# Layers 2 and 3 of a four-layer image kernel: index copies on VectorE, corner sums in PSUM, preparation of one image dealt over the sampling of the image before

## The diff under test

GpSimd no longer copies the index lists: VectorE copies a whole list together with the weights (`next_chunk`), into one of two buffers, at tap 5 of the chunk before. The first two of the three sums of a tile go to a PSUM bank (`acc`), the third reads PSUM and writes SBUF. To free that bank, the column convolution and the offset convolution share a bank, the gate and the table tiles another. L and T of image p+1 now both run during the sampling of image p, over its 72 taps: three matmuls of L behind each tap, then the group norm in three parts, then T at five taps a chunk, with the 13 index steps dealt over three taps. Steps that fall behind the last tap are done in the first taps of the next pass. One pass without sampling comes first, which does L and T of image 0. The body of a pass is unrolled over its 8 chunks, `xn2` and `xn` have two buffers each, and the clearing of buffers and the loads of constants share a block with the work. The functions `gate_tap`, `column_tap` and `table_unit` hold the matmuls of the old `gate_taps`, `column_taps` and `chunk` one at a time.

```diff
-    FIRST = 20
     NCLEAR = -(-E // RING)
     TAB_DMA = 8 * 16
+    LU = GT + K7
+    L_PE, L_ROWS, L_GATE, L_UPDATE = {}, {}, {}, {}
+    for i in range(NCH):
+        for j in range(LU):
+            L_PE.setdefault(1 + (LU * i + j) // 3, []).append((i, j))
+        L_ROWS[LU * i // 3] = i
+        L_GATE[2 + (LU * i + GT - 1) // 3] = i
+        L_UPDATE[2 + (LU * i + LU - 1) // 3] = i
+    NORM_AT = max(L_UPDATE)
+    T_AT = NORM_AT + 4
+    STEPS = ((0, 5), (5, 9), (9, NM))
+    T_PE, T_ROWS, T_TILE, T_OFFS, T_TURN, T_MASK, T_INDEX = {}, {}, {}, {}, {}, {}, {}
+    for i in range(NCH):
+        at = T_AT + 5 * i
+        for j in range(TAPS + 1):
+            T_PE.setdefault(at + 5 * j // 11, []).append((i, j))
+        T_ROWS[at - 1] = i
+        T_TILE[at + 1] = i
+        T_OFFS[at + 5] = i
+        T_TURN[at + 6] = i
+        T_MASK[at + 7] = i
+        for n, steps in enumerate(STEPS):
+            T_INDEX[at + 7 + n] = (i, steps)
+    ALL = NCH * TAPS
...
-            xn2 = sb2("l2_xn", [P, ROWS + 2 * PADH, WP])
+            def bank(name, shape):
+                return ctx2.enter_context(nc.psum_tensor(name, shape, F32))
+            xn2 = sb2("l2_xn", [P, 2, ROWS + 2 * PADH, WP])
             gate = sb2("l2_gate", [P, CH])
-            prod = sb2("l2_prod", [P, CH])
...
-            idx_now = sb2("d_idx_now", [P, NG], U32)
+            idx_now = sb2("d_idx_now", [P, 2, NG], U32)
...
-            ps_off = ctx2.enter_context(nc.psum_tensor("d_ps_off", [P, CH], F32))
-            ps_om = ps_off[:, 0:NT * NO].rearrange("p (t o) -> p t o", o=NO)
-            ps3 = ctx2.enter_context(nc.psum_tensor("l2_ps_conv", [P, CH], F32))
-            ps4 = ctx2.enter_context(nc.psum_tensor("l2_ps_gate", [P, CH], F32))
-            ps_tab = ctx2.enter_context(nc.psum_tensor("d_ps_tab", [P, NT, P], F32))
-            ps_s = [ctx2.enter_context(nc.psum_tensor(f"d_ps_s{i}", [P, NT, P], F32)) for i in range(3)]
-            ps_out = ctx2.enter_context(nc.psum_tensor("d_ps_out", [P, CH], F32))
+            ps_a = bank("l_ps_a", [P, CH])
+            ps_b = bank("l_ps_b", [P, NT, P])
+            ps_c = bank("l_ps_c", [P, CH])
+            ps_om = ps_c[:, 0:NT * NO].rearrange("p (t o) -> p t o", o=NO)
+            acc = bank("d_acc", [P, NT, P])
+            ps_s = [bank(f"d_ps_s{i}", [P, NT, P]) for i in range(3)]
+            ps_out = bank("d_ps_out", [P, CH])
...
-            def passes(eng, body, head=lambda pL, pT, pG: None, before=lambda: None, end=lambda: None):
-                def chunks(pL, pT, pG, first=False):
-                    head(pL, pT, pG)
-                    if first:
-                        before()
-                    for c in (0, 1):
-                        body(pL, pT, pG, c, c, c > 0 or not first)
-                    with eng.Fori(1, NCH // 2 - 1) as j:
-                        for i in range(2):
-                            body(pL, pT, pG, 2 * j + i, i, True)
-                    for c in (NCH - 2, NCH - 1):
-                        body(pL, pT, pG, c, c % 2, True)
-                chunks(0, None, None)
-                chunks(1, 0, None)
-                chunks(2, 1, 0, True)
-                with eng.Fori(2, B - 1) as p:
-                    chunks(p + 1, p, p - 1)
-                chunks(None, B - 1, B - 2)
-                chunks(None, None, B - 1)
+            class Pass:
+                def __init__(self, p, sampling=True, preparing=True, first=False):
+                    self.p, self.sampling, self.preparing, self.first = p, sampling, preparing, first
+                    self.q = p + 1
+                def ahead(self, at, n):
+                    if self.preparing and n in at:
+                        return self.q, at[n]
+                    if self.sampling and n + ALL in at:
+                        return self.p, at[n + ALL]
+                    return None
+            def passes(eng, image, before=lambda: None, end=lambda: None):
+                image(Pass(-1, sampling=False))
+                before()
+                image(Pass(0, first=True))
+                with eng.Fori(1, B - 1) as p:
+                    image(Pass(p))
+                image(Pass(B - 1, preparing=False))
...
-                    def gather(pL, pT, pG, c, par, prev):
-                        if pG is None:
+                    def image(s):
+                        if not s.sampling:
                             return
-                        gG = NCH * pG + c
-                        pool.wait_ge(s_math, NM * gG + (NM + CREDIT))
-                        for m in range(NG):
-                            if m in (0, FIRST):
-                                lo, hi = (0, FIRST) if m == 0 else (FIRST, NG)
+                        if s.first:
+                            pool.wait_ge(s_clear, 16 * NCLEAR)
+                        pool.wait_ge(s_tab, TAB_DMA * NCH * s.p + (TAB_DMA * NCH + CREDIT))
+                        apart(pool, s_passed)
+                        for c in range(NCH):
+                            gG = NCH * s.p + c
+                            pool.wait_ge(s_inow, gG + 1)
+                            apart(pool, s_passed)
+                            for m in range(NG):
+                                pool.wait_ge(s_mix, 3 * NG * gG + (mixed(m + NG - RING) - 3 * NG + CREDIT))
                                 apart(pool, s_passed)
-                                pool.tensor_copy(idx_now[:, lo:hi], IDX[:, gG % (2 * NCH), lo:hi]).then_inc(s_inow, 1)
-                                pool.wait_ge(s_inow, 2 * gG + (1 if m == 0 else 2))
-                            pool.wait_ge(s_mix, 3 * NG * gG + (mixed(m + NG - RING) - 3 * NG + CREDIT))
-                            apart(pool, s_passed)
-                            pool.indirect_dma_start(
-                                out=ring[:, m % RING, :], out_offset=None, in_=flat,
-                                in_offset=bass.IndirectOffsetOnAxis(ap=idx_now[:, m:m + 1], axis=0),
-                            ).then_inc(s_land[m % RING], 16)
-                    def whole_table(pL, pT, pG):
-                        if pG is not None:
-                            pool.wait_ge(s_clear, 16 * NCLEAR)
-                            pool.wait_ge(s_tab, TAB_DMA * NCH * pG + (TAB_DMA * NCH + CREDIT))
-                            apart(pool, s_passed)
-                    passes(pool, gather, whole_table)
+                                pool.indirect_dma_start(
+                                    out=ring[:, m % RING, :], out_offset=None, in_=flat,
+                                    in_offset=bass.IndirectOffsetOnAxis(ap=idx_now[:, c % 2, m:m + 1], axis=0),
+                                ).then_inc(s_land[m % RING], 16)
+                    passes(pool, image)
...
+                    def update(q, i):
+                        gL = NCH * q + i
                         after(dve, s_t3, gL)
                         after(dve, s_gate, gL)
-                        after(dve, s_x, gL, 1)
-                        dve.tensor_tensor(prod[:], ps3[:], gate[:], ALU.mult).then_inc(s_prod, 1)
+                        dve.tensor_tensor(gate[:], ps_a[:], gate[:], ALU.mult).then_inc(s_prod, 1)
...
+                    def image_norm(q, first, last):
+                        def do(step, make, alone=False):
+                            if not first <= step < last:
+                                return
+                            after(dve, s_gn, GN * q + step, 1)
                             if alone:
...
-                    def indices(pT, gT, c):
-                        step = 0
-                        def do(make):
-                            nonlocal step
-                            dve.wait_ge(s_math, NM * gT + (step + CREDIT))
-                            make().then_inc(s_math, 1)
-                            step += 1
-                        slot = gT % (2 * NCH)
...
+                    def indices(q, i, first, last):
+                        gT = NCH * q + i
+                        def do(step, make, alone=False):
+                            if not first <= step < last:
+                                return
+                            dve.wait_ge(s_math, NM * gT + (step + CREDIT))
+                            if alone:
+                                apart(dve, s_passed_dve)
...
+                    def next_chunk(p, c):
+                        gG = NCH * p + c
+                        dve.wait_ge(s_math, NM * gG + (NM + CREDIT))
+                        apart(dve, s_passed_dve)
+                        slot = gG % (2 * NCH)
+                        dve.tensor_copy(idx_now[:, c % 2, :], IDX[:, slot, :]).then_inc(s_inow, 1)
+                        dve.tensor_copy(w_now[:, c % 2, :], W4[:, slot, :]).then_inc(s_wnow, 1)
...
-                        for k in range(TAPS):
-                            if doG:
-                                for t in range(0, NT, 2):
-                                    first = 3 * (NT * k + t)
```

(251 more changed lines are left out.)

294 lines of the change are left out of this document (112 added, 182 removed).

## The computation

```python
# layer 2
t1 = conv(x, w1, 5x1); t3 = depthwise(t1, w3, 3x1)
t4 = einsum('nckhw,ckg->nghw', t2, w4)             # t2: three shifts of x along the width, gate of 8 groups
t5 = t4[:, None] * t3.reshape(n, c // g, g, h, w)
# layer 3
om = conv(x, offset_w, 3x3) + offset_b             # 27 channels: 9 taps x (dy, dx, mask)
py, px = dy + base_y, dx + base_x                  # one fractional point per pixel and tap
samp = corner(y0, x0) + corner(y0, x0+1) + corner(y0+1, x0) + corner(y0+1, x0+1)   # weighted by the fractions
samp = samp * sigmoid(m)
out = einsum('bckhw,ock->bohw', samp, dcn_w) + dcn_b
out = batch_norm(out) * gamma + beta;  return where(out >= 0, out, 0.1 * out)
```

## Baseline

| | |
|---|---|
| time, median of 3 (lowest, highest) | 7555.2 us (7547.92, 7561.26) |
| profiled execution | 7543.92 us, span 7542.1 us |
| busy share of the span: PE, DVE, ACT, POOL | 83%, 72%, 45%, 58% |
| gathers (POOL, L1202) | 2304, from 4210.6 to 7447.0 us |
| bytes of the gathers' queue | 629.56 MB |

### Profiler output for the unedited kernel

The page is one execution under the profiler, slowest core; times in us unless marked ns, Lnnn a source line. Parts: engine busy times, 40 slices in busy tenths (PEclk is TensorE's granted clock), DMA queues, the critical chain, the costliest instruction groups (busy, mean ns, idle before and its releaser), DMA issues. The chain is left out here.

```text
span 7542.1 us, 100137 instructions
## 1 busy us (share of the span) xinstructions
PE 6254.1 (83%) x20845; PEld 3314.4 (44%) x20845; DVE 5448.8 (72%) x12602; ACT 3408.7 (45%) x6458; POOL 4360.4 (58%) x4002
## 2 busy tenths in 40 slices
PE   4999999999969999999958777777778777776653
PEld 2444444444448888888843222222222222222221
DVE  5999999999975555666672577767677676776667
ACT  4777777777741111222212344444444444444444
POOL 4999999999930000100020577777777777777774
PEclk9999999999989999999979999888898888887655
DMA  4444444444440000000013577767677677777767
GB/s 180 169 178 177 168 169 169 168 167 168 169 159 0 3 0 0 0 0 0 0 59 89 159 210 219 213 208 209 207 213 214 204 209 213 207 217 215 207 198 280
DMA packets 418136, 1130.86 MB, mean 150 GB/s; under 512 B 61476, under 2 KB 193906, under 8 KB 376306
## 3 DMA queue, kind: packets, MB, share of 16 engines
q0 software_dynamic: 187200, 629.56, 28.4%
q1 hardware_dynamic: 230456, 496.79, 18.9%
HBM read 997.65 MB, written 128.46 MB: 149 GB/s over the span
## 5 line engine op out<-in xcount | busy, mean ns | idle before, releaser
L1202 POOL DMA_INDIRECT d_ring<-corner_table,d_idx_now x2304 | 2387.5, 1036 | 822.5 <-issue 448.4
L1522 DVE SCALAR_TENSOR_TENSOR d_mix<-d_ring,d_w_now,d_mix 128x128 f32<-128x128 f32 x6912 | 1945.1, 346 | 870.2 <-ACT d_mix L1265 845.5
L1265 ACT ACTIVATE d_mix<-d_ring,d_w_now 128x128 f32<-128x128 f32 x2304 | 909.8, 400 | 1663.1 <-DMA d_ring<-corner_table,d_idx_now 1567.0
L936 POOL TENSOR_TENSOR X<-X 128x512 f32<-128x512 f32 x1024 | 1289.3, 1276 | 182.2 <-DVE X L974 176.4
L1367 PE MATMUL d_ps_s<-small,d_mix 128*128 128x128 f32 x2304 | 626.3, 348 | 828.6 <-DVE d_mix L1522 826.0
L274 PE MATMUL prop_ps<-prop_parts,prop_w_hi 128*128 128x512 f32 x4536 | 1178.5, 404 | 1.3 <-DVE prop_parts L282 1.3
L974 DVE TENSOR_TENSOR_SCAN X<-X,m_pB 128x512 f32<-128x512 f32 x896 | 1132.9, 1270 | 0.0
L843 PE MATMUL m_pY<-X,small 128*128 128x512 f32 x2048 | 1030.7, 600 | 31.2 <-POOL X L936 28.5
L1367 PEld LDWEIGHTS d_ps_s<-small,d_mix 128*128 128x128 f32 x2304 | 336.9, 152 | 1474.9 <-DVE d_mix L1522 1215.4
L274 PEld LDWEIGHTS prop_ps<-prop_parts,prop_w_hi 128*128 128x128 f32 x4536 | 820.8, 189 | 189.5 <-DVE prop_parts L282 1.5
L242 ACT ACTIVATE prop_parts<-X 128x256 fp32r (+1 forms) x512 | 276.6, 541 | 1383.5 <-DVE X L298 1383.0
(11 more groups left out here) (224 smaller groups left out, 7038.5 us busy)
## 6 DMA issues: line engine op xcount, KB each, us to landing
X<-c_scratch SPq DMA_DIRECT2D x256, 1024.0 KB, 4.9
corner_table<-d_tT SPq DMA_DIRECT2D x512, 128.0 KB
d_ring<-corner_table,d_idx_now POOLq DMA_INDIRECT x2304, 3.7
X<-in_x SPq DMA_DIRECT2D x8, 2048.0 KB, 23.3
m_res<-in_x SPq DMA_DIRECT2D x64, 256.0 KB, 4.7
x_scratch<-m_res SPq DMA_DIRECT2D x64, 256.0 KB, 2.0
X<-x_scratch SPq DMA_DIRECT2D x8, 2048.0 KB, 9.5
prop_x<-x_scratch SPq DMA_DIRECT2D x8, 2048.0 KB, 11.7
```

Of the source, the lines that this page charges most:

```text
L936: pool.tensor_tensor(hc[:, n % NHC, :], h[:, n, :], Cb[:, n, :], ALU.mult).then_inc(s.HC, 1)
L1202: pool.indirect_dma_start(out=ring[:, m % RING, :], out_offset=None, in_=flat, in_offset=bass.IndirectOffsetOnAxis(ap=idx_now[:, m:m + 1], ...
L1265: act.activation(R[:, k % 3, t, :], ring[:, m % RING, 0:P], ACT.Copy, scale=w_now[:, par, 4 * m:4 * m + 1]).then_inc(s_r0, 1)
L1522: dve.scalar_tensor_tensor(R[:, k % 3, t + j, :], ring[:, m % RING, corner * P:(corner + 1) * P], w_now[:, par, 4 * m + corner:4 * m + cor ...
```

## Measured

The edit saved 5.4% of the run time.

The changed kernel takes 7147.94 us (median of 4 runs, 7144.32 to 7152.09) against 7556.21 us before: ratio 0.9461, 95% interval 0.9447 to 0.9475. The profiled execution took 7146.57 us, its span is 7144.4 us.

What follows compares the result with a forecast made beforehand. Sampling was taken as bound by GpSimd, issuing 2304 gathers. Savings of 47 + 220 + 75 = 342, plus some 20 us, given as 365 us, led from 7556.21 us to a predicted 7190 us, range 7040 to 7370.

Steps and rivals of the forecast that it cites:

- largest term: Sampling stage: two thirds of GpSimd's 327.2 us waiting for VectorE's corner sums to free a ring slot go, about 220 us.
- the length of the gathers: Sampling stage: GpSimd's gather durations, median 948 ns, were to stay as they were.
- The other terms: Outside the ring-slot waits: 75 us from the pre-pass, 47 us of index-copy waiting, some 20 us for copies and guards.
- corner sums in PSUM are neutral: VectorE's sampling sums: moving them to PSUM changes nothing, since VectorE has room; slower sums could give near 7650 us.
- VectorE delays gathers by its blocks, not by its total: Sampling: index math, group norm and column convolution's end delay gathers; VectorE is busy only 278.12 of 400 us.
- Index copies, 47 us of waiting and some 20 us for the copies: GpSimd in sampling: moving index copies off it saves 47 us of waiting, some 20 us for copies and guards.
- The single pass before the first gather, 75 us: Before sampling: convolving one image instead of two saves 51 us of column taps, with gate taps and waits some 75.
- Unrolled bodies cost about 0: Image passes: unrolled bodies may cost a little code loading, about 0.

## Looking back

### Why the prediction was right in its total and wrong in its largest term

**The cause of the result.** The median time fell by 408 us. Between the two profiled executions it is 398 us, 83 us of it before the first gather and 315 us in the sampling. In the sampling GpSimd's gathers set the pace in both kernels, and the main gain is that VectorE no longer holds them up: the gathers' busy time fell from 2387.5 to 2206.9 us because two of the three corner sums of a tile no longer read two SBUF operands, so that long runs of such reads are broken up. With the sums alone put back into SBUF the changed kernel took 7300.7 us, 152.8 us more, and its gathers 2346.5 us. With the results still written to PSUM but the second input read from SBUF it took 7300.28 us, so the reads are the cause and not the writes. The Trainium skill, page "SBUF — State Buffer", section "Who interferes with whom", says that a VectorE instruction with two SBUF inputs contends with a GpSimd instruction that reads SBUF. The runs agree for gathers that take their index list from SBUF, and show more: a 0.95 us gather took 5.00 us beside a run of 24 such sums and ended 0.82 us behind the run, as did (within 0.78 to 0.86 us) 40 of the 48 gathers over 2 us.

**The total: right, in part by luck.** 7190 us was forecast in a range of 7040 to 7370 us; 7147.9 us was measured. The largest term, 220 us of waiting for VectorE, measured 28 us, and a term that was put at nothing, the length of the gathers, measured 181 us: the two errors nearly cancel. The other terms came out 8 and about 30 to 40 us too low. (The terms as written add up to 362 us, not 365.)

**"Two thirds of the 327.2 us of waiting for VectorE go, about 220 us": this step failed.** The 327.2 us were 790 idle times put down to VectorE, but GpSimd leaves 0.30 us behind each gather whoever is named. 790 x 0.30 is 237 us that no change to VectorE could remove. Real waits for a ring slot were 42 us, before the 13th gather of an image. They are gone, but 14 us stand before the first gather of the later images instead: 28 us gained, not 220. The rest of the 327.2 us lay in gaps around index copies.

**"Gather durations stay" and "corner sums in PSUM are neutral": failed.** They were argued from VectorE having room. It had, and its sums are no faster in PSUM (346 ns before, 341 to 356 after). But the gathers before the change were longer than they need to be, and the profile showed it: mean 1036 ns and longest 8152 ns, at a median of 948. The mean less the median, 88 ns x 2304, is 203 us, of which 181 us went; that was the term to ask about. The forecast's own terms left it open: 2304 medians (2184 us), 822.5 us of idle time and 28.2 us of copies make 3035 us of the 3237 us that the gathers took.

**"VectorE delays gathers by its blocks, not by its total": half right.** Dealing the blocks over taps is worth 26.1 us by itself (7174.0 us with the blocks alone put back). It is worth 112.9 us when the sums read SBUF (7413.6 us with both put back against 7300.7 us). Behind a block VectorE works off what has landed in a longer run of sums, and a held gather mostly waits for the end of the run: runs over 4 us rose from 23 to 67 and gathers over 2 us from 42 to 93. With the blocks back but the sums in PSUM there were 71 such runs and no gather over 1.48 us. So the forecast saw the blocks but not the way by which they cost time, and the two parts of the change can't be priced one by one and added.

**Index copies, 47 us of waiting and some 20 us for the copies: right in kind, too small.** With the copies alone put back on GpSimd the kernel took 7243.5 us, 95.5 us more. The 46.9 us were only those gaps that the profile put down to the copy; others stand under VectorE or issue. The timeline shows all of them: 127 gaps of mostly about 1.1 us from gather to gather instead of 0.30, 106 us in all.

**The single pass before the first gather, 75 us: right.** It was 82.9 us: 48 us of column taps of a second image, 24 us of its gate taps and 8.5 us of their waits make up most of it.

**Unrolled bodies cost about 0: not contradicted, and not measured alone.** With the sums, the blocks and the index copies put back but the unrolled passes kept, the gathers ran 3253.4 us, 17 us more than before the change; that holds the unrolling and the new order of the preparation together.

**What stays open.** Why some gathers inside a run of two-input sums take 0.95 us and others wait for its end stays unknown. No run shows what part of a gather the reads get in the way of. Nor does any run change only the preparing pass; its gain is read from the two traces.

### What to carry to other kernels

Where GpSimd issues the transfers that set the pace, compare the mean and the longest of its instructions with the median before counting waits: time that another engine takes from it sits inside the instruction, under its own name. In such a kernel keep one operand of VectorE's long runs out of SBUF, even where VectorE has time to spare and gets no faster by it. And before an idle time is put down to a wait, look at its size in the timeline: a gap that is the same under every releaser is the engine's own.

### What the runs showed of the hardware

- A run of `scalar_tensor_tensor` with two SBUF inputs can hold up an indirect DMA on GpSimd to the end of the run: a gather that usually takes 0.95 us took up to 8.15 us before the change, and up to 4.42 to 5.49 us where the reads were put back. 40 of the 48 gathers over 2 us before the change ended 0.78 to 0.86 us behind the last sum of a run; most gathers in such runs were not held. With one input in PSUM in two sums of three, no gather exceeded 1.48 us in runs as long. Where the result is written made no difference (7300.7 and 7300.28 us).
- GpSimd leaves 0.30 us between two gathers; a 0.2 us copy of 16 to 20 indices between them makes it about 1.1 us (95.5 us for 128 copies).
- A 128x128 float32 sum on VectorE costs the same in PSUM as in SBUF, 341 to 356 against 346 ns.
